# A decoder layer on one Trainium2 core: the joined loop of cross-attention, router and shared expert in a new order on all engines

## The chip, the cores and the metric

The kernel runs on one core of one Trainium2 chip. The core has five engines with a queue each, which run their own instructions in order and wait for one another only through semaphores: PE (TensorE, matrix products), ACT (ScalarE), DVE (VectorE), POOL (GpSimd) and SP (SyncE, transfers only). The metric is the device time of one execution in microseconds (us), as the median of several runs; lower is better.

## The reference

One decoder layer in post-norm form on 64 sequences of 64 tokens with 256 features, 4,096 tokens in all, in float32. `rec` below is the second sublayer (its attention matrix A, summed over the batch, is found while the first one runs) and `ffn` the third.

```python
x = layernorm(x + attention(x))                      # 16 heads, causal, ALiBi
x = layernorm(x + rec(x, ctx, ctx))
x = layernorm(x + ffn(x))

def rec(x, k, v):                                    # retention, 2 heads of 128
    O = einsum('hst,bthe->bshe', A, V)               # V = v @ Wh
    Y = (O - mean(O)) / sqrt(var(O) + 1e-3) * gamma + beta
    return (relu(x @ wg) * Y) @ wo

def ffn(x):                                          # 64 experts, the best 6 of them
    w, idx = top_k(softmax(x @ gate_w.T), 6);  w = w / sum(w)
    routed = sum over the 6 of w * (silu(x @ w1[e].T) @ w2[e].T)
    g, u = split(x @ shared_gate_up.T)
    return routed + (silu(g) * u) @ shared_down.T
```

## The kernel before, in words

The tokens are NT = 32 tiles of 128. Five stages follow one another: the attention loop (to about 298 us), the **joined loop** that this change is about (to 712 us), tables that turn the counts of tokens per expert into lists (to about 742 us), the expert phase (to about 1,220 us) and the final sum and norm. The joined loop does for each tile the second sublayer, the router, the choice of six experts, the counting that gives each of the tile's 768 rows its place in lists kept by expert ("paging"), the shared expert, and the writing of each row to its six places in DRAM.

**What sets the order.** `tiles(eng, lags)` (L107) writes one engine's program out of a list of pairs (lag, stage). At step s the engine runs the listed stages from left to right, each for tile s minus its lag. As many steps as the largest lag needs, rounded up to four, are written out before the loop and after it; the rest is a loop of four steps to a pass. No engine sees another's list. They are tied by semaphores: `ev("co_ready", t)` is "c_out has been done for tile t". Every stage waits for its inputs and for the buffer that it overwrites (most are doubled, so t − 2; a single PSUM bank waits for t − 1).

**The stages, by engine.** The numbers are the lags before.

- PE, list at L737: `c_z_gate` 0 (L658 and L661: z = A·ctx and the gate x·wg), `ranks` 3 (L709: how many rows ahead of this one choose the same expert), `shared_down` 4 (L734), `c_out` 0 (L670: z·Wh), `c_transpose` 1 (L678), `x2_transpose` 2 (L694), `shared_up(0)` 3 (L723: the gate half g), `router` 2 (L702), `c_project` 1 (L686), `shared_up(1)` 3 (L723: the half u).
- ACT, list at L962: `z_evac` and `w_evac` 0 copy c_z_gate's results out of PSUM, `group_apply` 1 (L905) and `apply2` 2 (L913 to L915) apply the two norms, `scale_shift` 1, `x2t_evac` 2 (L931), `lg_evac` 2 (L954: the router's logits), `th_g` 3 (L960: tanh for the shared expert), `top6_negative`, `w_exp` and `top6_float` 3.
- DVE, list at L1403: sums and means of the two norms, `pair_in` (the last instruction of it, L1253, puts variance plus epsilon into one column of `pair_ve`), `pair_shift` 1 (L1264), `gated` (L1282), `top6…` 2, eight `page_…` stages 3 and `destinations` 3, `shared_gate` 3 (L1388), `shared_mul` 3 (L1395), `add_shared` 4.
- POOL, list at L1079: `pair` 1, `scatter` 4, `scatter_end` 5. `pair_rstd` (L1057) is one power instruction on a 128×2 tile: column 0 serves the group norm of tile t, column 1 the layer norm of tile t − 1. It waits for both. `scatter` (L1072) then issues six indirect DMAs, one for each chosen expert, which write the 128 rows of `row` to the places in `dest`. It waits for the normed rows (`ln2_done`), the places (`dest_done`) and the experts' numbers (`tope_done`).
- SP loads ctx tiles (`cn`) some tiles ahead.

So at POOL's step s the power serves the group norm of tile s − 1 and the layer norm of tile s − 2, and the six DMAs write tile s − 4.

## Time and profile before

| | us |
|---|---|
| median of three runs | 1332.91 (1329.04 to 1340.1) |
| the profiled execution | 1335.97, its span 1334.0 |
| joined loop, first to last row-writing DMA | 331.87 to 712.0 |
| mean granted TensorE clock over the span | 0.881 of full speed |
| PE / PEld / DVE / ACT / POOL busy over the span | 993.0 / 838.7 / 787.1 / 420.0 / 558.3 |

All rows below are of the profiled execution; times count from the start of its span. A row of the timeline has the start and the length in us, then engine, line, operation, output and inputs by the program's names, shape, and in brackets how long the engine had been idle before it and what ended that. "x12" behind a row means that twelve such instructions in a row are shown as one. A DMA instruction on POOL is the time in which POOL makes the descriptors; the data move later. The ends of matmuls are modelled by the profiler.

### The profile page before, as it was taken

How to read it: one execution, taken by the hardware profiler on the slowest of the kernel's cores; microseconds unless marked ns; L12 is line 12 of the kernel's file. 1: busy time of each engine (PE TensorE's matmuls, PEld its weight loads, DVE VectorE, ACT ScalarE, POOL GpSimd, SP SyncE). 2: the span in 40 equal slices, each digit the busy share in tenths (PEclk: the TensorE clock that was granted, in tenths of full speed). 3: DMA queues.
4: the chain of work that ended last, by engine and by line, in shares of the span. 5: the costliest groups of instructions: out<-in, count | busy, mean ns of one | idle time of the engine just before them, and what ended most of it. 6: DMA issues, size and time to landing. Idle time of an engine off the chain costs nothing.

```text
span 1334.0 us, 32657 instructions
## 1 busy us (share of the span) xinstructions
PE 993.0 (74%) x9108; PEld 838.7 (63%) x9108; DVE 787.1 (59%) x2480; ACT 420.0 (31%) x1061; POOL 558.3 (42%) x747
## 2 busy tenths in 40 slices
PE   6999999977777787787765888888977898884000
PEld 5788888866666676676653766666766676663000
DVE  6777777754455445545544654554644464553996
ACT  3555555533333333233320221222222222221121
POOL 0222222221555555555561244554544454444554
PEclk9999999987989988988986888899999998887555
DMA  8565555520222222222231555655655465543994
GB/s 255 158 181 179 179 179 179 175 81 20 86 77 75 79 81 75 74 82 74 75 129 50 170 173 164 201 172 159 200 164 166 154 213 177 175 146 147 303 316 167
DMA packets 136188, 197.12 MB, mean 148 GB/s; under 512 B 18397, under 2 KB 111062, under 8 KB 136152
## 3 DMA queue, kind: packets, MB, share of 16 engines
q1 hardware_dynamic: 70376, 106.16, 25.9%
q0 software_dynamic: 20032, 51.55, 10.6%
q10 hardware_dynamic: 45744, 38.96, 10.3%
q8 instruction: 18, 0.29, 0.1%
q14 instruction: 18, 0.15, 0.0%
HBM read 105.76 MB, written 95.03 MB: 151 GB/s over the span
## 4 chain that ended last, share of the span: by engine, by line
PE 56%; another core or an unknown queue 11%; DVE 10%; issue 9%; ACT 6%; ACTq 4%; DVEq 1%; DMA 1%; POOL 1%; SPq 0%; POOLq 0%
PE psum L763 7%; PE psum L786 6%; PE psum L723 6%; PE psum L544 5%; PE psum L734 4%; PE psum L767 3%; PE psum L780 3%; PE psum L603 3%; PE psum L796 2%; PE psum L557 2%; PE psum L533 2%; ACTq L980 2%; PE psum L568 2%; PE psum L670 2%
## 5 line engine op out<-in xcount | busy, mean ns | idle before, releaser
L1090 POOL DMA_INDIRECT expert_results<-arena,udest x224 | 236.0, 1054 | 275.2 <-issue 236.4
L1072 POOL DMA_INDIRECT expert_rows<-row,dest x192 | 187.6, 977 | 58.6 <-issue 57.9
L1488 DVE COPY arena<-arena 128x896 f32 x224 | 129.2, 639 | 95.6 <-PE psum L767 65.6
L763 PE MATMUL psum<-arena 128*128 128x256 f32 x448 | 131.3, 444 | 67.3 <-ACT arena L994 64.3
L763 PEld LDWEIGHTS psum<-arena 128*128 128x128 f32 x448 | 93.2, 219 | 88.4 <-ACT arena L994 70.1
L1470 DVE COPY arena<-psum 128x512 f32<-128x512 f32 x112 | 72.1, 686 | 85.8 <-remote 50.6
L786 PE MATMUL psum<-arena 128*128 128x128 f32 x896 | 116.6, 284 | 0.0
L1046 POOL TENSOR_TENSOR xnb<-xn,c_bout 128x256 f32<-128x256 f32 x32 | 23.3, 729 | 212.3 <-DVE ln_r L1172 202.7
L786 PEld LDWEIGHTS psum<-arena 128*128 128x128 f32 x896 | 105.9, 194 | 9.8 <-issue 9.8
L985 ACT ACTIVATE arena<-psum 128x512 f32<-128x512 f32 x56 | 33.5, 598 | 239.7 <-PE psum L767 158.6
L723 PE MATMUL psum<-x2t,c_sgu 128*128 128x128 f32 x768 | 101.1, 284 | 0.0
L723 PEld LDWEIGHTS psum<-x2t,c_sgu 128*128 128x128 f32 x768 | 99.3, 202 | 1.7
L1388 DVE SCALAR_TENSOR_TENSOR arena<-arena,psum 128x384 f32<-128x384 f32 x32 | 17.7, 554 | 136.4 <-ACT arena L960 136.4
L1057 POOL TENSOR_TENSOR pair_rs<-pair_ve,mhalf 128x2 f32<-128x2 f32 x33 | 23.7, 719 | 150.2 <-DVE pair_ve L1253 85.8
L734 PE MATMUL psum<-c_sdn,arena 128*128 128x256 f32 x192 | 68.5, 508 | 23.3 <-DVE arena L1395 23.3
L796 PE MATMUL psum<-c_ident,arena 128*128 128x128 f32 x448 | 60.4, 276 | 12.8 <-DMA arena<-expert_rows 10.4
L544 PE MATMUL psum<-xt,c_wqkv 128*128 128x128 f32 x512 | 66.9, 285 | 0.0
L767 PE MATMUL psum<-arena 48*128 48x256 f32 x448 | 65.7, 413 | 0.0
L780 PE MATMUL psum<-arena 128*64 128x128 f32 x896 | 62.2, 281 | 3.2 <-DVE arena L1470 3.2
L734 PEld LDWEIGHTS psum<-c_sdn,arena 128*128 128x128 f32 x192 | 43.4, 241 | 33.5 <-issue 18.4
L544 PEld LDWEIGHTS psum<-xt,c_wqkv 128*128 128x128 f32 x512 | 60.8, 195 | 5.8 <-issue 5.8
L1186 DVE TENSOR_TENSOR arena<-psum,arena 128x1024 f32<-128x1024 f32 x32 | 39.2, 1225 | 40.3 <-PE psum L582 40.3
(204 smaller groups left out, 2046.9 us busy)
## 6 DMA issues: line engine op xcount, KB each, us to landing
expert_rows<-zeros SPq DMA_DIRECT2D x64, 536.0 KB, 4.9
arena<-expert_rows ACTq DMA_DIRECT2D x224, 134.0 KB
arena<-in_w_experts SPq DMA_DIRECT2D x64, 448.0 KB
arena<-expert_results SPq DMA_DIRECT2D x32, 768.0 KB, 4.8
xn<-in_x SPq DMA_DIRECT2D x32, 128.0 KB, 2.1
cbt<-in_ctx_t SPq DMA_DIRECT2D x32, 128.0 KB, 4.7
cn<-in_ctx SPq DMA_DIRECT2D x32, 128.0 KB, 2.0
xt<-in_x_t ACTq DMA_DIRECT2D x30, 128.0 KB, 4.8
```

Source lines behind the costliest of these rows:

```text
L544: q = pe.matmul(ps[m], wqkv[:, c, col:col + P], xt[u][:, c, :], start=c == 0, stop=c == 1)
L723: q = pe.matmul(ps[:, m, :], sgu[:, c, col:col + P], x2t[u][:, c, :], start=c == 0, stop=c == 1)
L734: q = pe.matmul(ps_sd, sh[u][:, m, :], sdn[:, m, :], start=m == 0, stop=m == SC - 1)
L763: pe.matmul(ps_uy[:, v, :], uhm[:, 4 * u + v, :], uw[:, 4 * u + v, 2 * (IM + IQ) + D:UW], start=True, stop=False)
L767: m = pe.matmul(ps_uy[:, v, :], uhr[own, 2 * u + v // 2, :], uw[own, 4 * u + v, 2 * (IM + IQ):2 * (IM + IQ) + D], start=False, stop=True)
L780: m = pe.matmul(ps_hr[h * IQ:(h + 1) * IQ, j * P:(j + 1) * P], uw[:, 4 * u + v, c * (IM + IQ) + IM:(c + 1) * (IM + IQ)], uxt[:, 8 * u + 2 ...
L786: m = pe.matmul(ps_hm[:, v * P:(v + 1) * P], uw[:, 4 * u + v, c * (IM + IQ):c * (IM + IQ) + IM], uxt[:, 8 * u + 2 * v + c, :], start=c == ...
L796: m = pe.transpose(ps_ux[:, v // 2, (2 * (v % 2) + c) * P:(2 * (v % 2) + c + 1) * P], ur[:, 4 * u + v, c * P:(c + 1) * P], ident[:])
L1072: pool.indirect_dma_start(listd, bass.IndirectOffsetOnAxis(ap=dest[u][:, j:j + 1], axis=0), row[u][:], None).then_inc(sem(f"scatter{u}"), 16)
L1090: pool.indirect_dma_start(yd, bass.IndirectOffsetOnAxis(ap=udest[u][:, v:v + 1], axis=0), uy[:, 4 * u + v, :], None, bounds_check=T * K - ...
L1470: m = dve.tensor_copy(uxt[:, 8 * u + 4 * b:8 * u + 4 * b + 4, :], ps_ux[:, b, :].rearrange("p (c n) -> p c n", c=4))
L1488: dve.tensor_copy(uw[:, 4 * u + v, :], ring[:, bass.ds(e & (WS - 1), 1), :].rearrange("p a n -> p (a n)"))\
```

## The change

Nothing is computed differently; every stage has the same instructions. The four lists are put in a new order with new lags, and the waits that belong to them move along:

- **Layer norm a tile later.** `pair_in("ln2")` goes from lag 1 to 2, `apply2` from 2 to 3. The shared power now serves the group norm of tile t and the layer norm of tile t − 2 (before t − 1). At the end one more power and one more product are issued (two instead of one).
- **Router, top 6, ranks, counts and places** each a tile later (router 2 to 3, top6 2 to 3, ranks and pages 3 to 4); `scatter` from 4 to 5 and `scatter_end` from 5 to 6.
- **Shared expert.** `shared_up` from 3 to 4, `shared_down` from 4 to 5; `shared_up(0)` no longer waits for the product of the tile before (`sh_done`) but only for its gate (`sg_done`), and `shared_up(1)` for the product.
- **PE's order**: `ranks` and `c_project` (lag 1 to 2) come right after `c_z_gate`, and `x2_transpose` before `c_out`; the shared expert comes last.
- The largest lag of PE and DVE passes four, so eight steps in place of four are written out ahead of and behind their loops.
- DVE waits for the last `w_exp` before the final reciprocal of the weights.

```diff
@@ c_project @@
-                pe.wait_ge(*ev("xsh_done", t - 3))
+                pe.wait_ge(*ev("xsh_done", t - 4))
...
@@ shared_up @@
                     if g == 0:
                         pe.wait_ge(*ev("x2t_evac", t))
+                        pe.wait_ge(*ev("sg_done", t - 1))
+                    else:
                         pe.wait_ge(*ev("sh_done", t - 1))
...
@@ shared_down @@
-                pe.wait_ge(*clipped("ln2_sum", t + 2))
+                pe.wait_ge(*clipped("ln2_sum", t + 3))
...
-            tiles(pe, [(0, c_z_gate), (3, two(ranks)), (4, two(shared_down)), (0, two(c_out)), (1, two(c_transpose)),
-                       (2, x2_transpose), (3, two(shared_up(0))), (2, two(router)), (1, two(c_project)),
-                       (3, two(shared_up(1)))], ways=4)
+            tiles(pe, [(0, c_z_gate), (4, two(ranks)), (2, two(c_project)), (3, x2_transpose), (0, two(c_out)),
+                       (1, two(c_transpose)), (3, two(router)), (4, two(shared_up(0))), (5, two(shared_down)),
+                       (4, two(shared_up(1)))], ways=4)
...
@@ apply2 @@
-                act.wait_ge(*ev("pair_done", t + 1))
-                own = (u + 1) % 2
+                act.wait_ge(*ev("pair_done", t + 2))
+                own = u % 2
...
-            tiles(act, [(3, two(top6_negative)), (0, two(z_evac)), (3, two(w_exp)), (3, top6_float), (0, two(w_evac)),
-                        (1, two(group_apply)), (2, apply2), (1, two(scale_shift)), (2, two(x2t_evac)), (3, two(th_g)),
-                        (2, two(lg_evac))], ways=4)
+            tiles(act, [(3, apply2), (0, two(z_evac)), (1, two(group_apply)), (4, two(top6_negative)), (3, two(x2t_evac)),
+                        (4, top6_float), (0, two(w_evac)), (1, two(scale_shift)), (3, two(lg_evac)), (4, two(th_g)),
+                        (4, two(w_exp))], ways=4)
...
@@ pair_rstd @@
-                pool.wait_ge(*ev("ln2_ve", t - 1))
+                pool.wait_ge(*ev("ln2_ve", t - 2))
...
-                pool.wait_ge(*ev("ln2_done", t - 3))
+                pool.wait_ge(*ev("ln2_done", t - 4))
...
@@ scatter @@
-                if isinstance(t, int) and t == NT - 3:
-                    pair_rstd(NT, NT % 2)
+                if isinstance(t, int) and NT - 4 <= t <= NT - 3:
+                    pair_rstd(t + 4, t % 2)
...
-            tiles(pool, [(1, pair), (4, scatter), (5, scatter_end)], ways=4)
+            tiles(pool, [(1, pair), (5, scatter), (6, scatter_end)], ways=4)
...
@@ pair_product @@
-                dve.wait_ge(*ev("ln2_nm", t - 1))
+                dve.wait_ge(*ev("ln2_nm", t - 2))
...
-            tiles(dve, [(3, two(page_offsets)), (3, two(page_need)), (3, two(page_start)), (3, two(page_filled)),
-                        (1, pair_shift), (3, two(page_beyond)), (3, two(page_taken)), (3, two(page_base)),
-                        (3, two(page_place)), (3, two(page_moved)), (4, add_shared), (3, two(page_top)),
-                        (0, two(group_sums)), (3, destinations), (0, two(group_mean)), (1, two(gated)),
-                        (0, pair_in("gn", 0, 0)), (3, two(shared_gate)), (2, two(top6)), (1, two(residual2)),
-                        (2, two(top6_only)), (2, two(top6_index)), (1, two(sums2)), (2, two(top6_out)), (1, two(mean2)),
-                        (2, two(top6_mask)), (1, pair_in("ln2", 1, 1)), (3, two(shared_mul))], ways=4)
+            tiles(dve, [(1, pair_shift), (6, add_shared), (5, two(shared_gate)), (4, two(page_offsets)),
+                        (4, two(page_need)), (4, two(page_start)), (5, two(shared_mul)), (4, two(page_filled)),
+                        (4, two(page_beyond)), (4, two(page_taken)), (2, two(residual2)), (4, two(page_base)),
+                        (2, two(sums2)), (4, two(page_place)), (2, two(mean2)), (0, two(group_sums)),
+                        (2, pair_in("ln2", 1, 2)), (0, two(group_mean)), (4, two(page_moved)),
+                        (4, two(page_top)), (0, pair_in("gn", 0, 0)), (3, two(top6)), (4, destinations),
+                        (3, two(top6_only)), (3, two(top6_index)), (3, two(top6_out)), (1, two(gated)),
+                        (3, two(top6_mask))], ways=4)
...
+            dve.wait_ge(*ev("wexp_done", NT - 1))
             done(dve.reciprocal(winv[:], wsum[:]))
```

## Rows read from the trace of the kernel before

**Rows 1.** Windows: stretch, length; busy us (instructions) PE, PEld, DVE, ACT, POOL; PEclk, DMA share, GB/s

```profile
332.00:664.00 332.00, 251.31 (x1620) 222.70 (x1618) 171.64 (x891) 110.18 (x383) 177.14 (x189) 0.92 0.23 78
```

**Rows 2.** Timeline of POOL over one looped tile: start, length, instruction, idle before

```profile
540.60 0.72 POOL L1057 TENSOR_TENSOR pair_rs<-pair_ve,mhalf 128x2 f32<-128x2 f32 x1 [4.10 <-DVE pair_ve L1253]
541.51 1.03 POOL L1072 DMA_INDIRECT expert_rows<-row,dest  x1 [0.19 <-issue]
...
547.92 0.96 POOL L1072 DMA_INDIRECT expert_rows<-row,dest  x1 [0.30 <-issue]
552.93 0.72 POOL L1057 TENSOR_TENSOR pair_rs<-pair_ve,mhalf 128x2 f32<-128x2 f32 x1 [4.05 <-ACT row L954]
```

**Rows 3.** Timeline of PE, ACT and DVE over the same tile

```profile
541.90 0.16 DVE L1264 TENSOR_TENSOR pair_sh<-pair_nm,pair_rs 128x2 f32<-128x2 f32 x1
542.86 0.68 PE L670 MATMUL psum<-c_wh,zt 128*128 128x128 f32 x4 [0.19 <-ACT gn_y L905]
543.58 0.43 DVE L1132 BATCH_NORM_STATS2 gn_st<-psum 128x6 f32<-128x256 f32 x1
543.81 1.50 PE L723 MATMUL psum<-x2t,c_sgu 128*128 128x128 f32 x12
545.15 0.56 PE L702 MATMUL psum<-c_wgate,x2t 128*128 128x64 f32 x4
550.09 0.49 ACT L960 ACTIVATE arena<-psum 128x384 f32<-128x384 f32 x1 [5.21 <-remote]
550.61 0.56 DVE L1388 SCALAR_TENSOR_TENSOR arena<-arena,psum 128x384 f32<-128x384 f32 x1 [5.42 <-ACT arena L960]
```

**Rows 4.** Groups of instructions from 340 to 690 us: count, busy, mean ns, idle before

```profile
L1057 POOL TENSOR_TENSOR pair_rs<-pair_ve,mhalf 128x2 f32<-128x2 f32 x29 | 20.9, 720 | 113.3 <-ACT row L954 63.8 <-DVE pair_ve L1253 49.0 <-issue 0.6
L1388 DVE SCALAR_TENSOR_TENSOR arena<-arena,psum 128x384 f32<-128x384 f32 x29 | 16.1, 554 | 131.8 <-ACT arena L960 131.8
```

**Rows 5.** Timeline of POOL in the steps written out after the loop

```profile
676.19 0.72 POOL L1057 TENSOR_TENSOR pair_rs<-pair_ve,mhalf 128x2 f32<-128x2 f32 x1 [4.03 <-ACT row L954]
...
683.59 0.96 POOL L1072 DMA_INDIRECT expert_rows<-row,dest  x1 [0.30 <-issue]
685.17 0.72 POOL L1057 TENSOR_TENSOR pair_rs<-pair_ve,mhalf 128x2 f32<-128x2 f32 x1 [0.62 <-issue]
...
711.04 0.96 POOL L1072 DMA_INDIRECT expert_rows<-row,dest  x1 [0.30 <-issue]
```

**Rows 6.** Timeline of PE, ACT and DVE in the steps written out after the loop

```profile
679.93 1.50 PE L723 MATMUL psum<-x2t,c_sgu 128*128 128x128 f32 x12
681.47 0.49 ACT L960 ACTIVATE arena<-psum 128x384 f32<-128x384 f32 x1 [0.47 <-PE psum L723]
682.59 1.50 PE L723 MATMUL psum<-x2t,c_sgu 128*128 128x128 f32 x12
685.78 0.56 DVE L1395 SCALAR_TENSOR_TENSOR arena<-arena,psum 128x384 f32<-128x384 f32 x1 [0.70 <-remote]
...
691.38 1.56 PE L723 MATMUL psum<-x2t,c_sgu 128*128 128x128 f32 x12
698.89 0.55 DVE L1395 SCALAR_TENSOR_TENSOR arena<-arena,psum 128x384 f32<-128x384 f32 x1 [5.39 <-remote]
```

**Rows 7.** Windows: one looped tile; the sum over four windows of the fill

```profile
540.60:552.90 12.30, 8.57 (x60) 7.58 (x60) 6.21 (x34) 4.05 (x14) 6.56 (x7) 1.00 0.22 78
sum 34.00, PE 24.94 PEld 22.68 DVE 14.55 ACT 10.05 POOL 2.97; mean PE 6.23 PEld 5.67 DVE 3.64 ACT 2.51 POOL 0.74
```

**Rows 8.** One line's instructions: duration in ns, min/median/max

```profile
L1072 POOL DMA_INDIRECT expert_rows<-row,dest x192: 959/963/1124, 331.9 to 711.0; - x192
```

**Rows 9.** Timeline of POOL in the steps written out ahead of the loop

```profile
305.95 0.70 POOL L1057 TENSOR_TENSOR pair_rs<-pair_ve,mhalf 128x2 f32<-128x2 f32 x1 [14.07 <-DVE pair_ve L1253]
...
330.88 0.69 POOL L1057 TENSOR_TENSOR pair_rs<-pair_ve,mhalf 128x2 f32<-128x2 f32 x1 [8.49 <-DVE pair_ve L1253]
331.87 1.08 POOL L1072 DMA_INDIRECT expert_rows<-row,dest  x1 [0.29 <-issue]
```

More of the change, by code:

```diff
@@ L1348, in page_beyond @@
             def page_beyond(k, u):
-                if isinstance(k, int) and 2 * k + u == NT - 2:
-                    pair_product(NT, NT % 2)
+                if isinstance(k, int) and NT - 3 <= 2 * k + u <= NT - 2:
+                    pair_product(2 * k + u + 3, (u + 1) % 2)
                 dve.wait_ge(*paged("start", 2 * k + u))
```

## The prediction

> **What bounds the kernel now.** I read the windows by stage first: in the joined loop no engine is full. Over 332 us PE is busy for 251.31, DVE for 171.64, POOL for 177.14 [rows 1]. So a closed cycle of waits sets the pace, not an engine. The reader should next look at POOL's timeline over one tile [rows 2]: the power at 540.60, then six row-writing DMAs from 541.51 to 548.88 (a "train" of 7.37 us, one DMA every 1.27), then 4.05 us of idling until the next power at 552.93. The period is 552.93 − 540.60 = 12.33 us. The groups of instructions say that it is like this in every tile: the power's 29 executions stand behind 113.3 us of idle time, 3.9 each, released in turn by the layer norm's input (L1253) and by ACT [rows 4].
>
> What is late when the power waits? DVE shows it: L1388 idles 131.8 us over 29 tiles, 4.5 each, for ACT's tanh L960 [rows 4], and behind L1388 in DVE's list stand top 6, the sums and the layer norm's `pair_ve` (L1253) that the power needs. The tanh in turn waits for `shared_up(0)` on PE. Here is the odd thing: in the timeline of PE, ACT and DVE those matmuls ended at 543.81 + 1.50 = 545.31, and the tanh started at 550.09 [rows 3]. That is 4.78 us after its input's end and 1.21 us after the end of POOL's train (548.88). In the 28 looped tiles that I went through it always starts 1.1 to 1.2 us after the train's end. `c_out`, which ended at 543.54 in the same train, was seen at once, by L1132 at 543.58 [rows 3]. So a completion of PE that falls more than some 3 us into a train isn't seen until the train is over: prompt at 541.51 + 2.03, held at 541.51 + 3.80. I know no cause; I take it as this trace shows it. The Trainium skill, "TensorE: Matmul & The Clock Gate", section "The cost: per-tile semaphore tail", puts the delay from the last matmul to its semaphore at 25 + 4.7 per tile + 26.3 per increment ns, by which I estimate under 0.1 us where this trace shows 4.78. The trace disagrees, and the sum goes by the trace.
>
> The cycle therefore is: power, train, release of the held completions, tanh, L1388, top 6, norm, power. Its length is 0.72 + 0.19 + 7.37 + 1.21 and 552.93 − 550.09 = 2.84, together 12.33.
>
> **The change, part by part.** *The wait that is removed.* The power of step s now needs the group norm of tile s − 1, as before, and the layer norm's statistics of tile s − 3, where it needed s − 2. On DVE the layer norm's statistics (`sums2`, `mean2`, `pair_in`) now stand ahead of the top 6 and wait for `c_project` of a tile that had one more step; they no longer stand behind the tanh and the logits of the same step. `shared_gate` uses a tanh from the step before. So the 4.05 us of idling go. What is late next?
>
> - *POOL itself.* In the steps after the loop POOL once ran without an outside wait: power at 676.19, train's end at 684.55, 0.62 us of its own issue, power at 685.17 [rows 5]. That is a period of 8.98.
> - *PE.* One tile costs 8.57 us of busy time at full clock [rows 7], and 251.31/332 × 12.33 = 9.33 at the loop's mean granted clock of 0.92 [rows 1]. No matmul is added.
> - *The router's completion.* `router` now comes after `x2_transpose` in the step; from `pair_shift` (541.90) to the router's end (545.71) it took 3.81 us, of which 1.34 was `shared_up(0)` ahead of it (543.81 to 545.15), now behind it [rows 3]. So it ends between 541.90 + 2.47 and 541.90 + 3.81, that is 2.9 to 4.2 us into the train, on the edge between prompt and held. If it is held, `lg_evac`, top 6 and `destinations` come after the train, and the next train needs those places: 7.37 + 1.21 + some 0.9 (an estimate: L1388 and L1264 show 0.55 and 0.16 for such short steps) = 9.48.
>
> I take 9.2 us a tile, between 8.98 and 9.48 and near PE's 9.33.
>
> *Shared expert a step later, order on ACT and DVE, eight steps written out.* The same instructions; DVE's 6.21 and ACT's 4.05 us a tile [rows 7] stay below 8.98, so at nothing. If POOL's cover were gone, DVE's 6.21 would be next behind PE. `shared_up(0)` waiting for the gate in place of the product takes 0.56 us off a path that isn't the bound: nothing.
>
> *Last ends.* The second extra power and product cost 0.72 + 0.19 = 0.9 once. DVE's wait for `w_exp` costs nothing: that instruction of the last tile precedes the counting's end.
>
> *The fill.* The first scatter needs five steps, not four. Before, the first and fourth power stood at 305.95 and 330.88, 8.31 us a step [rows 9], with PE busy 73% (24.94 of 34.00) [rows 7]. Four such intervals in place of three, as long as before: first DMA at 305.95 + 33.2 + 1.0 = 340.2; at PE's pace, 73% of that: 331.2. I take 334, since the waits inside a step are what the new order loosens.
>
> *The sum.* Before, the trains run from 331.87 [rows 9] to 712.0 [rows 5], 380.1 us. After: 31 × 9.2 + 7.3 = 292.5, from 334 to 626.5, and 0.9 for the extra power: 627.4. Everything behind the last train (tables, expert phase, final norm) is untouched and shifts. Gain 712.0 − 627.4 = 84.6. The profiled execution of 1335.97 us becomes 1251.4; it lies 3.1 us above the median of the runs, which gives 1248.3. I predict 1248.
>
> **Bounds.** Below: 8.98 a tile with the fill at 331.2 gives 331.2 + 278.4 + 7.3 + 0.9 = 617.8, so 1241.8, or 1238.7 at the median; if POOL's 0.62 shrinks to the 0.30 between DMAs, 8.6 a tile, some 1227. Above: 9.48 with the fill at 340.2 gives 642.3, so 1263 at the median.
>
> **The rivals.**
>
> *More completions are held* (0.22). If PE falls behind POOL, `c_out` slides past 3.8 us into the train; then the group norm of the next power waits: 7.37 + 1.21 + about 1.2 for the norm's inputs (an estimate: L1132's 0.43 [rows 3] and a few steps like L1264's 0.16) + 0.2 + 0.91 = 10.9 a tile. Against it: 8.57 of PE work in 8.98; for it: 9.33 at the lower clock. Every tile: 334 + 337.9 + 7.3 + 0.9 = 680.1, so 1301; every second one, 10.2 a tile, 1279.
>
> *The trains get longer* (0.08). A DMA on POOL took 959 to 1124 ns [rows 8]; the first of the train, beside DVE's work, took 1.03 against 0.96 [rows 2]. With DVE busy over the whole train, 6 × 0.16 = 0.97 more at most: 9.95 a tile, 1273. The median of 963 speaks against it. The Trainium skill, "SBUF — State Buffer", section "Who interferes with whom", lets DVE and GpSimd lock each other out of a shared port pair for whole instructions; by that rule a denser DVE would starve the descriptors, and the spread of rows 8 shows at most 0.16 us of it.
>
> *The change does not open the cycle* (0.06). `c_z_gate` of the next tile ends inside the train too. If it is held, `z_evac`, `c_out` and the group norm all come after the train: 7.37 + 1.21 + some 2.6 (`z_evac`, `c_out`'s 0.68 and the 1.4 above) + 0.91 = 12.1 a tile, against a mean of (380.1 − 7.3)/31 = 12.03 before: about 1337.
>
> *Slower* (0.07). With trains close together, what releases the held completions may be missed. After the loop both are seen: matmuls that ended at 684.09 were seen at 685.78, in the gap between trains with the power in it, but those that ended at 692.94 only at 698.89, with the next train started 0.3 us behind the last [rows 6]. If gaps of 0.62 + 0.72 + 0.19 = 1.53 us are missed, two trains go to one release, and behind it stands a whole step of PE, 9.33: (2 × 7.37 + 1.53 + 1.15 + 9.33)/2 = 13.4 a tile, 334 + 415.4 + 7.3 + 0.9 = 757.6, so 1378. It decides from 12.03 a tile. The 685.78 speaks against it.
>
> *Nothing is held once the order is right* (0.03): 8.98, 1239 to 1248. By the Trainium skill's formula above (page "TensorE: Matmul & The Clock Gate") this would be the case.
>
> **Chances and range.** My forecast, 8.6 to 9.5 a tile, has 0.54. Its own range is 1227 to 1263. The range for 8 in 10 takes in most of the first two rivals: 1226 to 1296. A measurement of this kernel can tell about 1%, 13 us. Faster by more: 0.54 + 0.22 + 0.08 + 0.03 and a little of the third rival, 0.88. Within 1%: 0.05. Slower: 0.07.
>
> **What would show it.** POOL's idle time before L1057 falls from 3.9 to under 1 us a tile, and the powers stand 9.2 us apart. DVE's L1388 no longer idles 4.5 us for ACT. Trains stay at 7.4 us. The windows from 742 us on are only shifted. If the tanh still follows each train by 1.2 us while the powers stand close, the held completions are still there but off the path. The prediction is wrong if L1057 still waits over 2 us for `pair_ve` or if the trains exceed 8.3.

## The result and the profile after

| | before | after |
|---|---|---|
| median of 26 runs each, us | 1331.14 (1320.75 to 1345.72) | 1325.5 (1302.7 to 1336.87) |
| ratio, 95% interval | | 0.988 (0.9846 to 0.9913) |
| profiled execution, its span | 1335.97, 1334.0 | 1316.11, 1314.1 |
| joined loop, first to last row-writing DMA | 331.87 to 712.0 | 325.24 to 696.06 |
| expert phase, first to last result-writing DMA (L1090, after L1094) | 750.18 to 1223.22 | 739.81 to 1199.98 |

At most 1.2% faster, where 6% was forecast (1248 us) with a range of 1226 to 1296. The ratio goes by the faster runs of each kernel, those within 1.5% of its fastest, while the medians in the table, of all runs, lie 0.4% apart. The span of the profiled execution is 19.9 us shorter, but only about half of that is the joined loop's. Its last DMA comes 15.9 us earlier, the first instruction of DVE in the tables (L1421, after L1427) 10.2 us earlier (703.90 against 714.09). The rest is in the expert phase, which the change doesn't touch: it is 12.9 us shorter (460.2 against 473.0; the final stage is 3.4 longer), and over all profiled executions of this study, whose edits leave it alone, it takes between 455 and 486 us. A difference of 1% between whole runs is therefore hard to read, and the joined loop's own time is the better measure.

POOL's timeline shows what became of the pace. First the start of the loop, then two later steps and the end (start, length, instruction, idle before):

```profile
324.06 0.69 POOL L1061 TENSOR_TENSOR pair_rs<-pair_ve,mhalf 128x2 f32<-128x2 f32 x1 [4.81 <-DVE pair_ve L1257]
325.24 1.09 POOL L1076 DMA_INDIRECT expert_rows<-row,dest  x1 [0.49 <-issue]
...
332.75 0.73 POOL L1061 TENSOR_TENSOR pair_rs<-pair_ve,mhalf 128x2 f32<-128x2 f32 x1
...
343.40 0.73 POOL L1061 TENSOR_TENSOR pair_rs<-pair_ve,mhalf 128x2 f32<-128x2 f32 x1
...
357.67 0.72 POOL L1061 TENSOR_TENSOR pair_rs<-pair_ve,mhalf 128x2 f32<-128x2 f32 x1 [5.98 <-DVE pair_ve L1257]
...
538.33 0.72 POOL L1061 TENSOR_TENSOR pair_rs<-pair_ve,mhalf 128x2 f32<-128x2 f32 x1 [3.73 <-DVE pair_ve L1257]
539.51 1.03 POOL L1076 DMA_INDIRECT expert_rows<-row,dest  x1 [0.46 <-issue]
...
545.91 0.97 POOL L1076 DMA_INDIRECT expert_rows<-row,dest  x1 [0.30 <-issue]
551.02 0.72 POOL L1061 TENSOR_TENSOR pair_rs<-pair_ve,mhalf 128x2 f32<-128x2 f32 x1 [4.14 <-DVE pair_ve L1257]
551.98 1.28 POOL L1076 DMA_INDIRECT expert_rows<-row,dest  x1 [0.24 <-issue]
...
695.10 0.96 POOL L1076 DMA_INDIRECT expert_rows<-row,dest  x1 [0.30 <-issue]
```

The power L1061 (L1057 before) follows its predecessor after 8.69 us at first, without any idle time: that is the pace that was forecast. Then come 10.65 and 14.27, and from there most steps take 11.1 to 13.3 us, with a short run of steps of 8.7 and 10.1 now and then, each followed by one of 14.3 to 15.1. Over all trains the mean is (696.06 − 325.24 − 7.4)/31 = 11.7 us, against 12.03 before. POOL still idles ahead of the power, as in [rows 4], for DVE; PE's granted clock has fallen from 0.92 [rows 1] to 0.87. First groups of instructions from 330 to 660 us, then the windows (stretch, length, busy PE, PEld, DVE, ACT, POOL, PEclk, DMA share, GB/s):

```profile
L1061 POOL TENSOR_TENSOR pair_rs<-pair_ve,mhalf 128x2 f32<-128x2 f32 x28 | 20.2, 723 | 80.6 <-DVE pair_ve L1257 80.5
L1392 DVE SCALAR_TENSOR_TENSOR arena<-arena,psum 128x384 f32<-128x384 f32 x28 | 15.2, 544 | 0.0
L702 PE MATMUL psum<-c_wgate,x2t 128*128 128x64 f32 x109 | 21.7, 332 | 36.9 <-ACT x2t L934 29.2 <-issue 7.7
```

```profile
326.00:658.00 332.00, 257.79 (x1664) 234.39 (x1663) 178.55 (x917) 110.35 (x390) 189.48 (x199) 0.87 0.25 86
```

The wait of L1388 (now L1392), 131.8 us before, is gone. In its place the power waits for `pair_ve`, and PE idles 36.9 us ahead of `router`, 29.2 of them until the copy of x2t. One step shows why; the timeline of PE, ACT and DVE between the two powers at 538.33 and 551.02:

```profile
542.76 1.06 PE L661 MATMUL psum<-arena,c_wg 128*128 x8
543.71 1.11 PE L686 MATMUL psum<-c_wo,gt 128*128 128x256 f32 x4
544.65 0.38 PE L694 MATMUL psum<-c_ident,row 128*128 128x128 f32 x2
...
548.20 0.42 DVE L1293 TENSOR_TENSOR ln_r<-psum,xall 128x256 f32<-128x256 f32 x1 [1.11 <-remote]
548.20 0.38 ACT L934 ACTIVATE x2t<-psum 128x256 f32<-128x256 f32 x1 [3.34 <-remote]
548.64 0.66 PE L702 MATMUL psum<-c_wgate,x2t 128*128 128x64 f32 x4 [2.82 <-ACT x2t L934]
...
550.56 0.15 DVE L1257 TENSOR_SCALAR pair_ve<-gn_mv 128x1 f32<-128x1 f32 x1
```

`c_project` (L686) ended at 544.82, 5.3 us into the train, and `x2_transpose` (L694) at 545.03. DVE's residual (L1293) and ACT's copy (L934), which wait for them, both start at 548.20, 1.32 us after the train's end (546.88). It is the hold of [rows 3], on other stages. From there the residual, both norms' sums and L1257 take until 550.71, the power starts at 551.02 and the next train at 551.98. So the cycle is 7.37 of train, 1.32 of hold, 2.82 to the power and 0.96 to the next train: 12.47 us. It feeds itself: `router` starts only at 548.64, and what PE does from there to the next `c_project` (router, both halves of shared_up, shared_down, c_z_gate) makes that one late in the next train.

How late depends on PE's clock. The windows from the start of `router` to the end of `c_project`, first for the train at 564.20, then for the one at 539.51; below them `c_out`, the residual and the group norm's sums of the train at 564.20:

```profile
560.14:567.17 7.03, 7.03 (x55) 6.69 (x54) 5.66 (x31) 3.55 (x13) 3.08 (x4) 1.00 0.13 47
536.16:544.82 8.66, 8.66 (x54) 8.31 (x54) 4.26 (x24) 3.48 (x13) 4.81 (x6) 0.80 0.15 48
```

```profile
567.30 0.68 PE L670 MATMUL psum<-c_wh,zt 128*128 128x128 f32 x4
568.18 0.42 DVE L1293 TENSOR_TENSOR ln_r<-psum,xall 128x256 f32<-128x256 f32 x1
572.80 0.43 DVE L1136 BATCH_NORM_STATS2 gn_st<-psum 128x6 f32<-128x256 f32 x1 [3.37 <-remote]
```

PE has no gap in either window. At full clock the work takes 7.03 us; with the clock at the lower of its two levels (granted 0.50, 1.2 GHz) from 536.30 to 539.70, 8.66. At full clock `c_project` ends 3.0 us into the train and the residual runs within it, but `c_out`, which ends at 567.98, 3.8 us in, is held until 572.80, 1.17 us after the train's end, and with it the group norm. That step takes 11.2 us. So the stage that comes late is `c_project` in the steps of some 12.5 us, most of which have a stretch at the lower clock in this work, and `c_out` in the three of 11.2, which have none. Whether the lower clock is only a consequence of PE's waits wasn't tried.

A second thing is new. The page's row of the instruction queue, before and after, and DVE's timeline at 552 us:

```profile
q14 instruction: 18, 0.15, 0.0%
```

```profile
q14 instruction: 44, 0.36, 0.1%
```

```profile
552.26 0.19 DVE L1331 TENSOR_SCALAR chosen<-rest 128x64 bf16<-128x64 f32 x1
557.43 0.16 DVE L1268 TENSOR_TENSOR pair_sh<-pair_nm,pair_rs 128x2 f32<-128x2 f32 x1 [4.97 <-issue]
557.75 0.42 DVE L1405 TENSOR_TENSOR xall<-psum,row 128x256 f32 x1 [0.16 <-issue]
```

L1331 is the last stage of DVE's list and L1268 the first: this is the jump back of its loop, and DVE stands still there for 4.97 us, five times in the loop (5.0 to 5.9 us each), while packets of 8 KB come in on the instruction queue. Before, none came from 359 to 679 us.

### The profile page after: what moved, and what is told of

It is laid out like the page before. It is cut to its first block, busy times and chain, and to the rows that moved or that the text cites. A ratio compares the mean times of both kernels' runs of the same rounds, so it can differ in the third digit from the quotient of the medians.

```text
span 1314.1 us, 32626 instructions
## 1 busy us (share of the span) xinstructions
PE 989.8 (75%) x9108; PEld 842.5 (64%) x9108; DVE 791.3 (60%) x2481; ACT 417.3 (32%) x1061; POOL 562.3 (43%) x748
## 3 DMA queue, kind: packets, MB, share of 16 engines
q10 hardware_dynamic: 45744, 38.96, 10.6%
## 4 chain that ended last, share of the span: by engine, by line
PE 58%; issue 12%; another core or an unknown queue 9%; DVE 6%; ACT 5%; ACTq 3%; DMA 3%; POOL 1%; DVEq 1%; POOLq 0%; SPq 0%
PE psum L766 7%; PE psum L789 6%; PE psum L725 6%; PE psum L544 5%; PE psum L770 4%; PE psum L783 3%; PE psum L736 3%; PE psum L603 3%; PE psum L799 3%; PE psum L557 2%; PE psum L533 2%; DMA arena<-expert_results 2%; PE psum L568 2%; PE psum L661 2%
## 5 line engine op out<-in xcount | busy, mean ns | idle before, releaser
L1094 POOL DMA_INDIRECT expert_results<-arena,udest x224 | 235.9, 1053 | 268.1 <-issue 224.0
L1076 POOL DMA_INDIRECT expert_rows<-row,dest x192 | 190.3, 991 | 74.5 <-issue 66.8
L766 PE MATMUL psum<-arena 128*128 128x256 f32 x448 | 127.6, 434 | 56.4 <-ACT arena L998 47.8
L725 PE MATMUL psum<-x2t,c_sgu 128*128 128x128 f32 x768 | 114.9, 308 | 0.1
L725 PEld LDWEIGHTS psum<-x2t,c_sgu 128*128 128x128 f32 x768 | 110.3, 221 | 2.5 <-issue 0.3
L1061 POOL TENSOR_TENSOR pair_rs<-pair_ve,mhalf 128x2 f32<-128x2 f32 x34 | 25.0, 735 | 114.3 <-DVE pair_ve L1257 109.2
L799 PE MATMUL psum<-c_ident,arena 128*128 128x128 f32 x448 | 59.8, 277 | 10.5 <-DMA arena<-expert_rows 10.0
L783 PEld LDWEIGHTS psum<-arena 128*64 128x64 f32 x896 | 49.2, 139 | 24.7 <-issue 21.1
L736 PE MATMUL psum<-c_sdn,arena 128*128 128x256 f32 x192 | 58.7, 452 | 7.4 <-issue 7.3
L686 PE MATMUL psum<-c_wo,gt 128*128 128x256 f32 x128 | 40.3, 442 | 27.1 <-issue 14.6
```

The source lines that it names most:

```text
L725: q = pe.matmul(ps[:, m, :], sgu[:, c, col:col + P], x2t[u][:, c, :], start=c == 0, stop=c == 1)
L736: q = pe.matmul(ps_sd, sh[u][:, m, :], sdn[:, m, :], start=m == 0, stop=m == SC - 1)
L766: pe.matmul(ps_uy[:, v, :], uhm[:, 4 * u + v, :], uw[:, 4 * u + v, 2 * (IM + IQ) + D:UW], start=True, stop=False)
L783: m = pe.matmul(ps_hr[h * IQ:(h + 1) * IQ, j * P:(j + 1) * P], uw[:, 4 * u + v, c * (IM + IQ) + IM:(c + 1) * (IM + IQ)], uxt[:, 8 * u + 2 ...
L799: m = pe.transpose(ps_ux[:, v // 2, (2 * (v % 2) + c) * P:(2 * (v % 2) + c + 1) * P], ur[:, 4 * u + v, c * P:(c + 1) * P], ident[:])
L1076: pool.indirect_dma_start(listd, bass.IndirectOffsetOnAxis(ap=dest[u][:, j:j + 1], axis=0), row[u][:], None).then_inc(sem(f"scatter{u}"), 16)
```

## The experiments

Two theories. **H**: completions of PE that fall late in a train are held until it is over; that sets the pace in both orders, and the new order doesn't escape it. **F**: the new order does open the cycle, and the refills of DVE's instructions, which it brings along by its longer written-out part, eat the gain. Each ratio is against runs of the kernel before on the same chip in the same study.

**Refills away, order kept (F).**

```diff
+            for n in range(48):
+                dve.memset(fill[:, n:n + 1], 0.0)
             dve.wait_ge(sem("bias_consts"), n_bias)
```

> The changed kernel with 48 tiny memsets of DVE (one column each) ahead of its first wait, where DVE has nothing else to do, so that DVE's program behind them lies 48 instructions further on. Seen in the changed kernel: five times, at each jump back of DVE's joined loop, DVE stands still for 5.0 to 5.9 us between the last instruction of a pass (L1331) and the first of the next (L1268), with an instruction packet of 8 KB starting at the jump, and the page counts 44 packets of the instruction queue q14 where the kernel before has 18. Counted from those packets, DVE's loop of 269 instructions lies on four such blocks (11, 128, 128 and 2 instructions); moved by 48 it lies on three (91, 128, 50). Theory F (these refills cost the time): q14 goes back to about 20 packets, the 5 us pauses are gone, and the time falls by up to 5 x 5.3 = 26 us, to about 1298. Theory H (completions of PE that are held until POOL's train of DMAs is over set the pace, and the pauses lie inside that wait, since the step with the pause from 551.02 to 563.16 is 12.14 us long and its neighbours without one 12.69 and 11.30): the pauses go, the period stays at 11.5 to 12.5, and the time falls by under 8 us.

Ratio 1.0062 (1.0023 to 1.01); the joined loop takes 381.2 us, against 380.1 before and 370.8 in the changed kernel. The packets are gone from the loop and so are the pauses, but the power waits as before (its row from 340 to 600 us):

```profile
q14 instruction: 20, 0.16, 0.0%
```

```profile
L1061 POOL TENSOR_TENSOR pair_rs<-pair_ve,mhalf 128x2 f32<-128x2 f32 x21 | 15.1, 721 | 84.1 <-DVE pair_ve L1259 84.1
```

That is 4.0 us a tile. F is out as the place of the missing gain. As the moved kernel was even slower than the unmoved one had been, the changed kernel and another offset followed:

> The changed kernel itself, on the chip of this study, because the moved one was 0.6% slower than the kernel before and the changed one had been 1.2% faster. If moving DVE's program cost time by itself, this is again 1% faster than before (ratio 0.984 to 0.992) with the 5 us pauses of DVE at the jumps back; if the chips differ, it is 0.998 to 1.010 like the moved one. Theory H allows the first: a pause of DVE lets PE get through c_z_gate and POOL's train pass with few completions held, and a short step follows.

> The changed kernel with 64 tiny memsets ahead, in place of 48, so that DVE's loop lies at another offset on three blocks (75, 128, 66). With 48 the pauses were gone and the kernel was 0.6% slower than before, where the unmoved one is 1.1% faster. If the pauses themselves make the changed kernel faster (a stopped DVE lets a train pass with fewer completions waiting behind it, and some short steps of 8.7 to 10 us follow), this one is again without pauses and at 0.998 to 1.010 of the kernel before. If the 48 had another effect, it is at 0.985 to 0.995.

Unmoved 0.9894 (0.9851 to 0.9936), moved by 64, again without packets in the loop, 0.9941 (0.9894 to 0.9988). With the pauses and without them the changed kernel is thus between 1.1% faster and 0.6% slower than before. That the pauses help isn't shown: the second offset overlaps the unmoved kernel. What sets the two offsets apart stays open.

**The same refills in the old order.** The same memsets ahead of the kernel before:

> The kernel before with 32 such memsets of DVE at the same place. Counted from its packets, its DVE loop of 268 instructions lies on three blocks (39, 128, 101); moved by 32 it lies on four (7, 128, 128, 5). Theory F: packets of q14 now come in every pass of the joined loop, DVE pauses some 5 us at each of seven jumps back, and the time grows by as much of 7 x 5 = 35 us as isn't hidden in the 4 to 5 us that DVE idles per tile anyway: 5 to 30 us. If the blocks have nothing to do with it, no packets come within the loop and the time is that of the kernel before, within 5 us.

> The kernel before moved by 25 memsets. With 32 no packet came within the loop: the last block began 6 instructions ahead of the jump, and the first one seemed to end just ahead of the loop, so three blocks were enough. With 25 the first block should hold the loop's first few instructions and the last its last few: four blocks and one fetched ahead. Then q14 shows about 5 more packets per pass (18 to some 50) and DVE pauses some 5 us at each of the seven jumps. As the old cycle waits 4 to 5 us per tile for the tanh anyway, the time changes by less than 1.5% either way; if it grows by more, the refills cost what they last.

With 32 no packet came after the first pass (18 in all), where theory F had them in every pass: the count of blocks ahead of the run was off by a few instructions. The ratio is 1.0074 (1.0026 to 1.0122) even so, and the joined loop takes 386.3 us. With 25 they came in every pass:

```profile
q14 instruction: 49, 0.39, 0.1%
```

```profile
591.70 0.55 DVE L1397 SCALAR_TENSOR_TENSOR arena<-arena,psum 128x384 f32<-128x384 f32 x1
597.49 0.22 DVE L1335 TENSOR_TENSOR offset<-psum,fill 128x64 f32<-128x64 f32 x1 [5.23 <-issue]
```

The ratio is 1.0271 (1.0202 to 1.034), more than I expected: in the old order, whose steps are even, one step in four grows from 12.3 to 14.5 to 15.8 us. The joined loop takes 403.0 us, 16.7 and 22.9 more than the two loops without packets (386.3 and 380.1). The total of this execution (1341.48 us) shows less of it, as its expert phase happened to be 17.6 us shorter than in the kernel before. In the changed order the same pause fell into a wait: the step from 551.02 to 563.16 is 12.14 us with it.

**Short trains in both orders (H).**

```diff
-                for j in range(K):
+                for j in range(K // 2):
                     pool.indirect_dma_start(listd, ...
...
-                pool.wait_ge(sem(f"scatter{u}"), 16 * K * (k + 1))
+                pool.wait_ge(sem(f"scatter{u}"), 16 * (K // 2) * (k + 1))
```

> As the moved changed kernel, but only three of each tile's six row-writing DMAs are issued; the other three rows are left out, and the last stage sums rows of the lists in place of the experts' results, which are then incomplete. Only the joined loop is to be read. A train is then 3.6 us. Theory H: completions are held only from some 3 to 4 us into a train, so next to none is held, and the loop runs at PE's pace: 8.9 to 9.6 us a tile. If instead the waits among PE, ACT and DVE alone close the cycle, the period stays above 11; if all but the last half us of DMAs matters in proportion, it falls by 3.8 to about 8.4.

> The kernel before with three of each tile's six row-writing DMAs, as in the run of the changed order with half the DMAs (the other rows are left out and the last stage sums rows of the lists). Only the joined loop is to be read. Theory H: without long trains the old order isn't held up either; its cycle of power, 3.6 us of train, 1.2 us and 2.8 us is 8.5 us, below PE's pace, so the period is 8.9 to 9.8, as with the changed order (8.7 on average). If the changed order removes a wait of its own, the old one stays above 10.

One run each, in which three of the six rows of every token aren't written: 1230.75 us beside 1350.52 for the changed order, 1220.38 beside 1330.3 for the old one. The powers of the changed order (first) and of the old one (second):

```profile
540.02 0.73 POOL L1060 TENSOR_TENSOR pair_rs<-pair_ve,mhalf 128x2 f32<-128x2 f32 x1 [3.25 <-DVE pair_ve L1258]
548.34 0.72 POOL L1060 TENSOR_TENSOR pair_rs<-pair_ve,mhalf 128x2 f32<-128x2 f32 x1 [3.77 <-DVE pair_ve L1258]
556.84 0.72 POOL L1060 TENSOR_TENSOR pair_rs<-pair_ve,mhalf 128x2 f32<-128x2 f32 x1 [3.75 <-DVE pair_ve L1258]
```

```profile
539.37 0.72 POOL L1056 TENSOR_TENSOR pair_rs<-pair_ve,mhalf 128x2 f32<-128x2 f32 x1 [4.18 <-DVE pair_ve L1252]
547.89 0.72 POOL L1056 TENSOR_TENSOR pair_rs<-pair_ve,mhalf 128x2 f32<-128x2 f32 x1 [4.04 <-DVE pair_ve L1252]
556.40 0.72 POOL L1056 TENSOR_TENSOR pair_rs<-pair_ve,mhalf 128x2 f32<-128x2 f32 x1 [4.03 <-issue]
```

3.8 us less of train take 3.7 us off the old order's 12.33: 8.5 to 8.7 us in nearly every step, 8.6 on average, against 7.8 to 10.1 and 8.7 in the changed one. With next to nothing held the old order is as fast, so there is no other wait in it that the new order takes away. That 3.7 and 3.8 agree is chance: the tanh now starts 0.1 us after its input's end, so the 1.2 us of hold are gone as well, and PE, busy in the old order for 234.8 of the 260 us from 340 on (granted clock 0.99), may be the next limit.

**PE reordered.** `c_z_gate` ahead of `router`, and then `router` first (both moved by 48, and with ACT's `w_evac` right behind `group_apply`); the first of the two:

```diff
-            tiles(pe, [(0, c_z_gate), (4, two(ranks)), (2, two(c_project)), (3, x2_transpose), (0, two(c_out)),
-                       (1, two(c_transpose)), (3, two(router)), (4, two(shared_up(0))), (5, two(shared_down)),
-                       (4, two(shared_up(1)))], ways=4)
+            tiles(pe, [(0, c_z_gate), (4, two(router)), (5, two(shared_up(0))), (6, two(shared_down)), (5, two(shared_up(1))),
+                       (4, two(ranks)), (2, two(c_project)), (3, x2_transpose), (0, two(c_out)), (1, two(c_transpose))], ways=4)
```

> As the moved changed kernel (48 memsets), and PE's c_z_gate, 1.5 us of work that waits for nothing late, stands ahead of router in PE's list in place of behind shared_up(1), so that it fills the time in which PE waits for the copy of x2t; ACT's w_evac goes up behind group_apply so that it doesn't wait. Theory H: what PE does between the release of x2t and the next c_project gets 1.5 us shorter, so c_project, x2_transpose and c_out end some 1.5 us earlier in the next train, mostly ahead of the point from which completions are held (3 to 4.5 us into it): period 9 to 10.5 in most steps and 1240 to 1275. If the held completions don't set the pace, the time is that of the moved kernel within 1%.

Ratio 0.9632 (0.9563 to 0.9701), and 10.3 to 10.6 us in every step from 345 us on; the time, 1298.87 us beside 1350.52, is above the 1240 to 1275 that I expected. POOL, PE, ACT and DVE around one train's end:

```profile
553.30 0.96 POOL L1075 DMA_INDIRECT expert_rows<-row,dest  x1 [0.30 <-issue]
554.28 0.73 POOL L1060 TENSOR_TENSOR pair_rs<-pair_ve,mhalf 128x2 f32<-128x2 f32 x1
557.25 1.03 POOL L1075 DMA_INDIRECT expert_rows<-row,dest  x1 [2.24 <-issue]
...
550.65 0.56 PE L702 MATMUL psum<-c_wgate,x2t 128*128 128x64 f32 x4
555.64 0.23 ACT L939 ACTIVATE lg<-psum 128x64 f32<-128x64 f32 x1 [4.43 <-remote]
556.25 0.17 DVE L1386 TENSOR_SCALAR dest<-top_place 128x6 int32<-128x6 f32 x1
```

Now `c_project` and `c_out` end early in the train, the power follows it at once, and the next to be held is `router`: ended at 551.21, seen at 555.64, 1.38 us after the train's end (554.26). Behind it come top 6, the places and then the next train. This is the branch of the forecast that was priced at 9.48; it takes 10.45, mostly since from ACT's copy of the logits to the first DMA it is 1.61 us and not 0.9.

> As the version with c_z_gate early, but router stands ahead of c_z_gate in PE's list. There the power followed the train at once, and the next train waited 2.2 to 2.3 us for the places (L1386), because top 6 in DVE's list ahead of them waited for the logits, whose completion ended 4.3 to 4.9 us into the train and was held. Now router ends some 1.0 us earlier (c_z_gate is 12 matmuls), 3.3 to 3.9 us into the train. Theory H: if that is early enough, the places come within the train and the period falls from 10.45 towards 9.0 to 9.6: 1255 to 1285 on this chip; if it is still held, the period stays at 10.4 and the time within 0.5% of that version. A gap of under 1.2 us between trains could also keep completions from being released: then the period rises above 11.

Ratio 0.9831 (0.9757 to 0.9905), worse than with c_z_gate first: the joined loop takes 357.6 us against 336.0. Runs of steps of 9.1 to 10.3 us are broken by two or three of 12.6 to 15.5:

```profile
486.73 0.72 POOL L1060 TENSOR_TENSOR pair_rs<-pair_ve,mhalf 128x2 f32<-128x2 f32 x1
487.98 1.03 POOL L1075 DMA_INDIRECT expert_rows<-row,dest  x1 [0.52 <-issue]
502.23 0.76 POOL L1060 TENSOR_TENSOR pair_rs<-pair_ve,mhalf 128x2 f32<-128x2 f32 x1 [6.89 <-DVE pair_ve L1258]
```

Here the places came in time, the next train began 0.52 us after the power, and the step took 15.5 us; in the four steps ahead of it, where the train had to wait 1.6 to 2.0 us, it was 9.7 to 10.2. In this stretch an early start seems to undo itself by taking away the gap in which completions are let go; no run isolates that.

**A pause in the train.** Two spare powers between the third and the fourth DMA, first in the version with `c_z_gate` early:

```diff
                 for j in range(K):
+                    if j == K // 2:
+                        for n in range(2):
+                            pool.wait_ge(*ev("gap_done", 2 * t + n - 1))
+                            pool.tensor_tensor(gap[:], eps[:, 0:1].to_broadcast([P, 2]), mhalf[:].to_broadcast([P, 2]),
+                                               ALU.pow).then_inc(sem("gap_done"), 1)
                     pool.indirect_dma_start(listd, ...
```

> As the version with c_z_gate early, and POOL runs two spare powers on a tile of its own (0.72 us each) between the third and the fourth DMA of every train, so that no DMA is made for some 2 us in the middle of it. If completions of PE are held as long as POOL goes from DMA to DMA and let go some 1.2 us after the last one's end, those of router and c_z_gate come 1.2 us after the third DMA's end and not after the sixth's, the places no longer wait, and the train grows to 9.3 us: period 10.1 to 10.6. If only the end of a whole train lets them go (its landing, or the power), they stay held until then and the period grows by some 2 us to 12.4.

One run, 1247.01 us beside 1330.3, a ratio of 0.937 where the same version had 0.9632 without the pause: POOL does more and a tile takes 9.8 us in place of 10.5. So it is the run of DMAs without a pause that holds the completions, not the train's end as such. Then the decisive pair, the same pause in the old order and in the changed one:

> The kernel before, in its old order, with two spare powers on POOL between the third and the fourth DMA of each train. Theory H (what holds PE's completions is the run of DMAs on POOL without a pause; the order of the loop is secondary): shared_up(0) ends 3.8 us into the train, is let go within 1 us of the third DMA's end, at some 4.5 us, so the tanh and the 2.84 us behind it are over while the train (9.0 us now) still runs; POOL is then the bound with 0.9 + 9.0 = 9.9 us a tile: 75 us less, about 1255. If the old order is bound by its own waits as well, the period stays above 11 (over 1295).

> The changed kernel with the same two spare powers in each train, nothing else. Theory H: router and c_project are let go in the middle of the train, POOL is the bound, 9.8 to 9.9 us a tile, about 1250, as with c_z_gate early, and within 1% of the kernel before with the same gap. If c_z_gate's place was needed too, 10.5 to 12.

The old order 0.935 (0.9312 to 0.9388), 1250.9 us; the changed one 0.9428 (0.9386 to 0.9471), 1258.15 us. POOL, PE and ACT of the old order with the pause, and its power's row from 340 to 600 us:

```profile
549.37 1.03 POOL L1078 DMA_INDIRECT expert_rows<-row,dest  x1 [0.18 <-issue]
...
551.98 0.96 POOL L1078 DMA_INDIRECT expert_rows<-row,dest  x1 [0.30 <-issue]
552.96 1.77 POOL L1076 TENSOR_TENSOR gap<-eps,mhalf 128x2 f32<-128x2 f32 x2
554.90 1.03 POOL L1078 DMA_INDIRECT expert_rows<-row,dest  x1 [0.17 <-issue]
...
552.13 1.50 PE L724 MATMUL psum<-x2t,c_sgu 128*128 128x128 f32 x12
553.78 0.49 ACT L961 ACTIVATE arena<-psum 128x384 f32<-128x384 f32 x1 [0.59 <-PE psum L724]
```

```profile
L1058 POOL TENSOR_TENSOR pair_rs<-pair_ve,mhalf 128x2 f32<-128x2 f32 x26 | 19.0, 730 | 1.8 <-issue 0.8 <-DVE pair_ve L1259 0.5
```

`shared_up(0)` ends at 553.63, 4.3 us after the train's first DMA, and the tanh starts at 553.78, where it waited 4.78 us in [rows 3]. POOL's idle time ahead of the power is 1.8 us in 26 tiles. How long must the pause be?

> The version with c_z_gate early, with one spare power in each train in place of two. The pause without a DMA is then some 1.1 to 1.2 us where two made it 1.7. In the runs so far completions came 0.6 to 1.0 us after the third DMA's end: then one is enough, POOL's cycle falls by 0.78 to 9.05, and the time by 31 x 0.78 = 24 us against the two, to about 1225, unless PE (8.6 to 9.3 us a tile) now runs late. If it isn't enough, the period is 10.4 to 10.5 or irregular.

> The kernel before with one spare power in each train. Theory H, if one is enough: POOL is bound at 9.05 us a tile or PE at 8.6 to 9.3; about 1230, a tenth of a per cent to 1% from the version with c_z_gate early and one power. If one is too short in the old order, 11 to 12.4.

> The kernel before with a pause between the two that were tried: one spare power (0.72 us) and one spare 128x1 product (0.19 us) in the middle of each train. Two powers (no DMA for 1.7 us) gave an even period of 9.8 to 10.3 with every completion let go by 1.2 us after the third DMA; one power (0.9 us) gave 9.0 and 11.8 to 12.7 in turn. If what is needed lies under 1.3 us, POOL's cycle of 9.3 to 9.4 holds in every step and the time is about 15 us below that with two powers (ratio 0.92 to 0.93); if it lies above, steps of 9.3 and of 11 to 12.5 alternate (ratio 0.94 to 0.96).

One power doesn't let go of everything in every step: 0.9509 (0.9447 to 0.9572) with c_z_gate early and steps of 9.0 to 10.7 us, and in the old order 0.9561 (0.9491 to 0.9631), with steps of 9.0 to 9.5 and of 10.1 to 12.7 us in turn. One power and a short product gave steps of 9.3 and of 9.5 to 10.5, ratio 0.9467 (0.9398 to 0.9536). The joined loops of the profiled executions take 305.9 and 327.3 us with one power, 302.1 with one and the short product, and 317.7 in the old order with two. So which pause is best isn't shown; by its ratio the fastest version found is the kernel before with two spare powers in each train.

## Why the prediction was wrong

**What bounds the kernel: right.** The cycle through held completions is what the old kernel waits for: with half the DMAs the tanh isn't held and the period falls from 12.33 to 8.6 us, and a pause in the train brings POOL to full use.

**The step that failed** is "so the 4.05 us of idling go", with the list of what is late next behind it. It named POOL, PE and the router's completion, and left c_project and x2_transpose out; `c_out` stood among the rivals alone. In the new order `c_project` stands behind a whole round of PE's work that starts with `router`, and `router` waits for x2t. Once x2t was held, `c_project` came 5.3 us into the next train and was held too. In place of the 4.05 us POOL idled 80.5 us in 28 steps for `pair_ve`, 2.9 each. The forecast's own pace (8.69, 8.68 and 8.60 us) is seen only in the few steps in which PE was ahead. I had this as "more completions are held" at 10.9 a tile and a chance of 0.22, for PE falling behind through its clock and with `c_out` as the stage. That rival had part of it: `c_out` is the stage in the steps of 11.2 us, which have the full clock, and the lower clock makes it `c_project` in most of those of 12.5. It lacked the held x2t, which keeps PE late at either clock, and it had 1.2 us for the norm's inputs where the whole chain of residual and norms of 2.82 us came behind. At 11.7 a tile the outcome lies nearer to "the change does not open the cycle" (12.1, 0.06), which had nearly the right result with another stage, c_z_gate.

**"Slower"** named a train that begins too soon after the last and so keeps the completions held. That may be behind the single steps of 14 to 15.5 us, each after a short one; it didn't come in every second step.

**Longer trains**: no. A DMA took 991 ns on average against 977, 0.1 us a train.

**The fill** was mis-sized the other way: the first DMA came at 325.24, not at 334, as the first powers stand 3.8 to 5.5 us apart where the old order had 7.2 to 9.2. **The end** was to shift unchanged. From the last DMA to the end of the span it is 622.0 us before and 618.1 after: DVE's first instruction in the tables comes 7.8 us after the last DMA where it was 2.1, and the expert phase is 12.9 us shorter, within what it varies by from run to run.

**"Eight steps written out: at nothing"** missed the refills. In the changed order they cost nothing that the runs can show (joined loops of 370.8 and 373.9 us with them, 371.5 and 381.2 without); in the old one the same refills cost 16.7 to 22.9 us of the joined loop.

## What to carry to other kernels

When a wait ends a fixed time after another engine's burst, first shorten or split the burst and see whether the period follows; only then reorder. Here two spare instructions in the middle of POOL's train gave 6.5%, and a new order on four engines at most 1.2%. Read such a gain in the stage that was changed: a stage that nobody touched varied by 31 us here. A forecast that takes one held completion off the path should ask, for each stage behind it, when it will now end within the next burst. And code written out ahead of a loop moves the loop: look at the instruction queue's packets before and after.

## What the runs showed of the hardware

**Held completions.** While POOL issues row-writing DMAs one after another, completions of PE that fall late in the run are seen only some 1.2 to 1.4 us after its last DMA. The trace also records when a semaphore rises, which shows it without any waiting engine: in the 27 looped trains of the kernel before, that of `shared_up(0)` rose 3.2 to 4.8 us after its matmuls' end and 1.06 to 1.19 us after the train's end, that of `c_out`, in the 23 trains that have the record, within 0.02 us. PE itself went on meanwhile (`router` started at 545.15 [rows 3]). The point from which they are held isn't fixed: in the old order the first held one ended 3.8 to 5.4 us into the train. In the changed one a few are delayed from 2.6 us on, and some are let go while the train still runs: that of `ranks`, which ended at 543.87 (L709), rose 1.27 us later, at 545.14. One `c_project` that ended 7.4 us into the train, at 559.36, wasn't delayed at all. A pause of 1.7 to 2.0 us without a DMA, after three of them, let go what had been held; one of 0.9 us didn't always. ACT's and DVE's completions weren't held in any step that I read. What in the chip does it stays open.

**Refills of DVE's instructions.** Counted in the trace's records, DVE's loop has 269 instructions (268 before), and packets of 8 KB start 128 instructions apart. Where, by the instructions counted between packets, the loop lay on three such blocks, nothing was fetched within it after the first pass; on four, five packets came in each pass, with a pause of 5 us at the jump back. The Trainium skill, "Runtime: NRT & Kernel Launch", section "Instruction fetch mechanics", says that a taken branch to a block that is no longer held makes the engine wait for a fetch; the traces agree, with 4.97 and 5.23 us. It gives blocks of 16 KiB and a store of 32 KiB: the store fits what was seen (four blocks and one fetched ahead are more than 32 KB), the block here is 8 KB by the packets.
